# Single-pass products for twelve adjacency blocks, weights sent by head, and new instruction orders

### What does this kernel compute?

```python
# graph layer, on x' = layernorm(x), adj 2048 x 2048
neighbor_node_features = adj @ x'
neighbor_edge_features = einsum('ij,ji->i', adj, adj)[:, None]
x = x + concatenate((x', neighbor_node_features, neighbor_edge_features), 1) @ weight + bias
# attention layer, on layernorm(x): b=1, n=4 heads, e=4 experts, d=32
sx = einsum('bsh,ndh->bnsd', x, hl_w) + hl_b
q = einsum('bnsd,neod->bneso', sx, wq); k, v = sx @ wk, sx @ wv
att = softmax(einsum('bnesd,bntd->bnest', q, k) * d ** 0.5 + causal)
out = einsum('bnest,bntd->bnesd', att, v)
# gate over experts, layernorm, fc1, relu, fc2, layernorm, gate over heads
```

### What does the change do?

The 12 blocks whose source tokens lie in an earlier group than the target, and which have no edge products, are split into a high part, rounded to float32r by ScalarE, and the rest, by GpSimd; the normed tokens are split in the same way, once for each of three groups. Their product is then three float32r matmuls for each tile (high by high, high by low, low by high) in place of one float32 matmul. The parts lie in space of keys and queries that is used later. Six weight matrices that are block diagonal come as their 32 x 32 blocks and are laid out whole on the chip; the rows of ones of the last group's keys come by a small DMA after the last split block. Buffers of the tail are carved out of `xn` and `strips`. All priorities in `RANKS` and `BUMPS` are new (about 400 numbers, shown by one line), with some estimated durations.

```diff
+BY_HEAD = ("k", "v", "q", "fc1", "fc2", "centre")
+BY_HEAD_AT = dict(zip(BY_HEAD, (0, 1, 2, NE + 2, NE + 3, NE + 4)))
+N_BY_HEAD = NE + 5
...
+SPLIT = [n for n, (g, first) in enumerate(LOADS) if first // GT < g]
+PARTS_RING = 2
...
+def freed(n):
+
+    return low_of(n) if n in SPLIT else acc_of(n)
...
-    "warm": (43.46, 60.3, -113.64, 83.44), "key_ones": (586.94, 284.34, 148.09, 453.74), "masks": (105.86, 1, 1, 1),
...
+    "a_high": (1, -47.11, -12.77, -109.36), "a_low": (1, -109.78, 95.69, -51.06), "a_low_v": (1, 1, 1, 1),
...
-MB = 3.5
+MB = 3.3
...
-        add(("key_ones", h), "ACT", 1.9, [("key_ones", h - 1)] if h else [])
+        add(("key_ones", h), "ACT", 1.45, [("key_ones", h - 1)] if h else [])
     add(("masks",), "ACT", 0.43, [("rest_w",)])
+    add(("expand",), "ACT", 1.9, [("rest_w",)])
...
+    for q in range(NG - 1):
+        add(("x_high", q), "ACT", 0.62, [("xn", q), ("xn_b", q)])
+        add(("x_low", q), "POOL", 1.5, [("x_high", q)], shared=True)
+    for k, n in enumerate(SPLIT):
+        after = [("block", n)] + ([acc_of(SPLIT[k - PARTS_RING])] if k >= PARTS_RING else [])
+        after += [("key_ones", NH - 1)] + ([("a_high", SPLIT[k - 1])] if k else [])
+        add(("a_high", n), "ACT", 1.0, after)
+        if n in LOW_VECTOR:
+            add(low_of(n), "DVE", 1.25, [("a_high", n)] + ([low_of(SPLIT[k - 1])] if k else []), shared=2)
+        else:
+            add(low_of(n), "POOL", 2.4, [("a_high", n)] + ([low_of(SPLIT[k - 1])] if k else []), shared=True)
+    add(("late_ones",), "SP", 0.0, [acc_of(SPLIT[-1])])
     for n, (g, first) in enumerate(LOADS):
...
-        add(acc_of(n), "PE", (8 * GW, 0.02), after, claim=ACC_BANK[g] if acc_of(n)[2] == 0 else None)
+        if n in SPLIT:
+            after += [low_of(n), ("x_low", first // GT)]
...
+        x_parts = sb("x_parts", [P, 2, (NG - 1) * GT, H], F32R)
+        a_part = sb("a_part", [P, BLOCK_TILES, GW], F32R)
...
+        def parts_of(k):
+
+            if k % PARTS_RING:
+                return keys[:, 0:2, GW * LATE:S], keys[:, 2:4, GW * LATE:S]
+            return queries[:, LATE].rearrange("p (a h) i e q -> p a (h i e q)", a=2), a_part[:]
...
+                    sp.dma_start(compact(), a["weights_by_head"]).then_inc(by_head_in, 16)
...
-                        sp.wait_ge(s["acc"], nth(*acc_of(n - BLOCK_RING)))
+                        before = freed(n - BLOCK_RING)
+                        sp.wait_ge(s[before[0]], nth(*before))
...
+                elif kind == "late_ones":
+                    sp.wait_ge(s["acc"], nth(*acc_of(SPLIT[-1])))
+                    sp.wait_ge(s["key_ones"], NH)
+                    sp.dma_start(keys[KR:KR + 4, :, GW * LATE:S].bitcast(F32), keys[KR:KR + 4, :, 0:GW].bitcast(F32)).then_inc(ones_in, 16)
...
+            pool.memset(whole[:], 0.0).then_inc(consts, 1)
...
+                elif kind == "x_low":
+                    q = name[1]
+                    pool.wait_ge(s["x_high"], nth("x_high", q))
+                    pool.tensor_tensor(x_parts[:, 1, tiles(q), :], xn[:, tiles(q), :], x_parts[:, 0, tiles(q), :].bitcast(F32), ALU.subtract
+                                       ).then_inc(s["x_low"], 1)
+                elif kind == "a_low":
+                    n = name[1]
+                    high, low = parts_of(SPLIT.index(n))
+                    pool.wait_ge(s["a_high"], nth("a_high", n))
+                    pool.tensor_tensor(low, blocks[:, n % BLOCK_RING, :, :], high.bitcast(F32), ALU.subtract).then_inc(s["a_low"], 1)
...
-                    act.activation(keys[KR:KR + 4, h, :].rearrange("r (b c) -> r b c", c=P),
-                                   ones[KR:KR + 4, :].unsqueeze(1).to_broadcast([4, NT, P]), ACT.Copy).then_inc(s["key_ones"], 1)
+                    act.activation(keys[KR:KR + 4, h, 0:GW * LATE].rearrange("r (b c) -> r b c", c=P),
+                                   ones[KR:KR + 4, :].unsqueeze(1).to_broadcast([4, GT * LATE, P]), ACT.Copy).then_inc(s["key_ones"], 1)
...
+                elif kind == "expand":
+                    act.wait_ge(consts, 4)
+                    act.wait_ge(by_head_in, 16)
+                    for h in range(NH):
+                        rows = slice(D * h, D * h + D)
+                        last = act.activation(whole[rows, :, rows], compact()[rows], ACT.Copy)
+                    last.then_inc(s["expand"], 1)
+                elif kind == "x_high":
+                    q = name[1]
+                    act.wait_ge(s["xn"], nth("xn", q))
+                    act.wait_ge(s["xn_b"], nth("xn_b", q))
+                    act.activation(x_parts[:, 0, tiles(q), :], xn[:, tiles(q), :], ACT.Copy).then_inc(s["x_high"], 1)
+                elif kind == "a_high":
+                    n = name[1]
+                    k = SPLIT.index(n)
+                    act.wait_ge(block_in[n % BLOCK_RING], 16 * (n // BLOCK_RING + 1))
+                    act.wait_ge(s["key_ones"], NH)
+                    if k >= PARTS_RING:
+                        act.wait_ge(s["acc"], nth(*acc_of(SPLIT[k - PARTS_RING])))
+                    act.activation(parts_of(k)[0], blocks[:, n % BLOCK_RING, :, :], ACT.Copy).then_inc(s["a_high"], 1)
...
+                    if n in SPLIT:
+                        pe.wait_ge(s[low_of(n)[0]], nth(*low_of(n)))
+                        pe.wait_ge(s["x_low"], nth("x_low", first // GT))
                     for j in range(BLOCK_TILES):
-                        last = pe.matmul(bank[:], xn[:, first + j, :], blocks[:, n % BLOCK_RING, j, :],
-                                         start=i == 0 and j == 0, stop=i == BLOCKS - 1 and j == BLOCK_TILES - 1)
+                        opens, closes = i == 0 and j == 0, i == BLOCKS - 1 and j == BLOCK_TILES - 1
+                        if n in SPLIT:
+                            high, low = (part[:, j] for part in parts_of(SPLIT.index(n)))
+                            pe.matmul(bank[:], x_parts[:, 0, first + j, :], high, start=opens, stop=False)
+                            pe.matmul(bank[:], x_parts[:, 0, first + j, :], low, start=False, stop=False)
+                            last = pe.matmul(bank[:], x_parts[:, 1, first + j, :], high, start=False, stop=closes)
+                        else:
+                            last = pe.matmul(bank[:], xn[:, first + j, :], blocks[:, n % BLOCK_RING, j, :], start=opens, stop=closes)
```

More of the change, by code:

```diff
@@ L203 @@
[L203 to L214, removed]
@@ new lines @@
+    "xnT": (67.65, 545.7, 102.57, 297.21), "zero": (-236.14, 446.53, -12.67, -356.22),
+    "cols": (351.87, -330.03, -277.77, 70.31), "edge_sum": (-225.48, -15.2, 297.74, 400.16),
+    "nbr": (-212.58, -214.21, 45.67, 69.66), "base": (-80.23, 2475.3, -5.45, -48.65),
+    "edge_w": (-459.95, -295.8, -33.82, 105.65), "group": (63.15, -335.02, -170.14, 36.09),
[4 rows of a table added]
+    "sxT": (240.56, 405.98, -150.72, -5.44), "keys": (-531.75, -188.36, -240.83, -40.7),
+    "queries": (412.3, -15.89, -309.96, 357.51), "hi_k": (-288.16, 520.73, 96.93, -22.95),
@@ new lines @@
+    "lo_k": (525.95, -2260.73, 770.3, 287.99), "hi_q": (376.63, 191.48, 113.8, -29.74),
+    "lo_q": (-97.76, -1281.61, 85.55, 36.86), "values": (-101.69, -56.52, 167.74, 961.16),
+    "v": (111.57, 129.63, -487.53, 239.07), "own": (280.79, -481.86, -245.23, 61.81),
+    "own_back": (-84.69, -337.76, 128.55, 45.24), "acc": (-374.55, 82.04, 585.16, 1697.24),
+    "edge": (-94.94, -226.54, 45.4, -236.04), "col_sum": (35.87, -404.45, 12.48, 96.25),
+    "chunk": (-287.89, -628.94, 429.42, -95.02), "cmax": (187.51, -113.1, 156.61, -70.25),
@@ L236 @@
 BUMPS = {
[L237 to L244, removed]
+    ("warm", 8): 10.3, ("base", 0): -104.8, ("hi_q", 0, 2): 277.2, ("lo_k", 0, 3): 85.9, ("xn", 1): 139.2,
+    ("base", 1): 97.8, ("hi_q", 1, 3): 21.7, ("edge_sum", 2): 152.9, ("xn2T", 2): -23.4, ("features", 2): -160.5,
+    ("v", 2): -2.9, ("xnT", 3): -27.3, ("edge_sum", 3): -205.2, ("features", 3): -127.0, ("queries", 3): -103.4,
+    ("lo_k", 3, 2): 65.8, ("hi_k", 3, 3): 1657.6, ("values", 3): 103.5, ("a_low", 20): 149.1, ("acc", 0, 7): -19.2,
+    ("acc", 1, 2): 52.1, ("acc", 1, 6): -129.9, ("acc", 2, 0): -10.5, ("acc", 2, 5): -123.4, ("acc", 3, 5): 43.7,
+    ("edge", 0, 11): 61.3, ("edge", 1, 4): 59.7, ("edge", 1, 6): -40.7, ("edge", 1, 9): 12.0, ("col_sum", 1, 2): 44.3,
+    ("chunk", 0): -116.5, ("chunk", 4): 1.3, ("chunk", 19): 84.2, ("turn_max", 1, 0): 78.6, ("cmax", 25): -179.5,
+    ("chunk", 30): -37.1, ("cmax", 35): 148.6, ("chunk", 37): 1456.2, ("cmax", 38): 83.1, ("chunk", 44): 40.4,
+    ("chunk", 48): -116.4, ("cmax", 56): -65.8, ("cmax", 62): -93.2, ("cmax", 68): -167.6, ("chunk", 69): 45.6,
+    ("chunk", 74): 140.3, ("cmax", 78): 71.4, ("exp", 23): -70.0, ("scores", 46): -93.2, ("scores", 51): 180.1,
+    ("scores", 54): 265.1, ("scores", 75): -167.0, ("add_pair", 6): -168.0, ("add_quad", 5): 38.3,
+    ("gate_g",): -165.0, ("fc1", 0): -58.2, ("early", 1): 210.9, ("fc2", 1): -49.1, ("fc_m", 1): -7.5,
 }
@@ L291, in tasks @@
```

(55 more changed lines are left out.)

109 lines of the change are left out of this document (65 added, 44 removed), and 22 rows, old and new, of the table RANKS.

### Where does the old version spend its time?

One profiled execution on the slowest core, in us unless ns is written; L12 is line 12 of the kernel. 1 busy time (PEld: TensorE's weight loads), 2 busy tenths in 40 slices (PEclk: granted clock), 3 DMA queues, 4 the chain that ended last, 5 costly groups with the idle time before them and its releaser, 6 DMA issues.

```text
span 213.9 us, 4045 instructions; the slowest of 8 cores (211.8 to 213.9 us)
## 1 busy us (share of the span) xinstructions
PE 200.1 (94%) x1355; PEld 118.6 (55%) x1355; DVE 155.0 (72%) x441; ACT 111.7 (52%) x235; POOL 41.6 (19%) x41
## 2 busy tenths in 40 slices
PE   5699799999999999999999999999999999999970
PEld 2244244655346556486555775757677776576440
DVE  2459983493868782679868888898778686996744
ACT  8932121243771348923359745799484679442111
POOL 3004330010000000300000307560596920000000
PEclk9999999999999999999999999999799999999996
DMA  5999999999999997860000000000000000000000
GB/s 130 300 306 323 338 339 327 264 327 338 345 333 327 308 286 238 221 228 18 3 0 2 0 9 12 5 0 0 3 0 3 2 3 0 3 3 15 0 0 12
DMA packets 10564, 28.72 MB, mean 134 GB/s; under 512 B 1200, under 2 KB 2096, under 8 KB 10544
## 3 DMA queue, kind: packets, MB, share of 16 engines
q1 hardware_dynamic: 10544, 28.46, 41.9%
HBM read 28.19 MB, written 0.26 MB: 133 GB/s over the span
## 4 chain that ended last, share of the span: by engine, by line
PE 77%; DVE 10%; DMA 5%; issue 3%; ACT 2%; SPq 2%; DVEq 0%; ACTq 0%
PE bank_A L1342 21%; PE bank_O L1455 6%; DMA strips<-adj_rows 5%; PE bank_S L1421 4%; PE bank_E L1356 4%; PE bank_A L1442 3%; PE bank_E L1442 3%; PE bank_O L1471 3%; PE bank_S L1442 2%; PE bank_A L1421 2%; PE bank_M L1421 2%; PE bank_M L1372 2%; DVE probs L803 2%; PE bank_M L1364 2%; PE bank_M L1455 1%
## 5 line engine op out<-in xcount | busy, mean ns | idle before, releaser
L1342 PE MATMUL bank_A<-blocks,xn 128*128 128x512 f32 x128 | 61.0, 599 | 1.7 <-DVE xn L922 1.7
L1342 PEld LDWEIGHTS bank_A<-blocks,xn 128*128 128x128 f32 x128 | 22.7, 190 | 23.0 <-issue 22.2
L803 POOL TENSOR_TENSOR probs<-probs 128x768 f32<-128x768 f32 (+3 forms) x12 | 18.5, 1550 | 86.8 <-PE bank_O L1455 86.2
L994 DVE TENSOR_REDUCE chunk_max<-bank_S 128x1 f32<-128x512 f32 (+1 forms) x39 | 24.4, 625 | 9.4 <-PE bank_S L1421 9.1
L1421 PE MATMUL bank_S<-keys,queries 96*128 96x512 f32 (+1 forms) x39 | 19.0, 486 | 0.0
L945 DVE CUSTOM_DVE_ANT_0 strips<-strips,blocks 128x512 f32<-128x512 f32 (+3 forms) x24 | 14.3, 605 | 2.9 <-DMA strips<-adj_rows 2.6
L803 POOL TENSOR_TENSOR blocks<-blocks 128x1024 f32<-128x1024 f32 x6 | 14.2, 2379 | 9.4 <-PE bank_O L1455 8.8
L1310 PE MATMUL bank_S<-ident_bf 128*128 128x512 bf16 x48 | 13.2, 419 | 2.2 <-POOL ident_bf L865 2.2
L1225 ACT ACTIVATE keys<-bank_S 32x512 fp32r<-32x512 f32 x24 | 14.1, 589 | 1.4 <-PE bank_S L1393 1.0
L994 DVE TENSOR_REDUCE chunk_max<-bank_A 128x1 f32<-128x512 f32 (+1 forms) x20 | 12.4, 630 | 2.6 <-PE bank_A L1421 2.4
L945 DVE CUSTOM_DVE_ANT_0 probs<-probs,blocks 128x512 f32<-128x512 f32 (+3 forms) x16 | 11.7, 757 | 1.3 <-DMA probs<-adj_rows 1.2
(11 more groups left out here) (291 smaller groups left out, 415.4 us busy)
## 6 DMA issues: line engine op xcount, KB each, us to landing
blocks<-adj_turned SPq DMA_DIRECT2D x32, 512.0 KB, 13.8
strips<-adj_rows SPq DMA_DIRECT2D x12, 256.0 KB, 13.3
probs<-adj_rows SPq DMA_DIRECT2D x12, 256.0 KB, 14.3
strips<-adj_diagonal SPq DMA_DIRECT2D x3, 640.0 KB, 7.9
x<-x_tokens SPq DMA_DIRECT2D x4, 256.0 KB, 10.1
pack<-weights SPq DMA_DIRECT2D x1, 837.5 KB, 17.5
probs<-adj_diagonal SPq DMA_DIRECT2D x1, 640.0 KB, 14.7
pack<-weights SPq DMA_DIRECT2D x1, 320.0 KB, 11.7
```

The source lines that it names most:

```text
L803: last = engine.tensor_tensor(total, total, prob_view(other, strip, many), ALU.add)
L994: dve.reduce_max(chunk_max[:, g, 2 * h + half, c:c + 1], bank_of("chunk", i)[:, 0:cols], AX).then_inc(s["cmax"], 1)
L1342: last = pe.matmul(bank[:], xn[:, first + j, :], blocks[:, n % BLOCK_RING, j, :], start=i == 0 and j == 0, stop=i == BLOCKS - 1 and j == B ...
```

### What were the times without the change?

| | us |
|---|---|
| median of 3 runs (lowest to highest) | 215.69 (214.73 to 216.01) |
| the profiled execution's own time | 215.65 |
| its span, slowest core (spans of the 8 cores) | 213.9 (211.8 to 213.9) |
| TensorE matmul busy | 200.1 (94%) |
| VectorE busy | 155.0 (72%) |
| ScalarE busy | 111.7 (52%) |
| GpSimd busy | 41.6 (19%) |

### Faster or slower?

The edit saved 0.74% of the run time.

The changed kernel takes 214.71 us (median of 20 runs, 213.31 to 218.36) against 215.90 us before (20 runs, 214.73 to 217.02). The ratio is 0.9926, with a 95% interval of 0.9908 to 0.9943: 1.6 us less, where 3.4 us were forecast. Two later comparisons gave 0.999 (0.9952 to 1.0028) and 0.9955 (0.9926 to 0.9985).

What follows compares the result with a forecast made beforehand. The prediction took TensorE to bound the kernel where the change acts, busy without a gap from 60 to 120 us; twelve blocks at 0.28 us save 3.4 us, other terms zero: 215.7 less 3.4 is 212.3 us, range 209.5 to 216.5.

Steps and rivals of the forecast that it cites:

- The saving on TensorE: Blocks at 60 to 120 us: six single passes (1.44 us) replace four float32 records (1.72 us); twelve blocks give 3.4 us.
- What it adds lies off the path if the orders are right: GpSimd's subtractions, ScalarE's twelve copies (some 1 us each) and VectorE's work fit into idle time, costing the path nothing.
- GpSimd's 29 us for twelve blocks: Twelve subtractions, priced by a same-size sum of 2.379 us, on GpSimd, all but empty between 60 and 120 us.
- scenario of a slower kernel: GpSimd's subtractions slow VectorE, or copy and subtraction hold back products and loads: 218 us; slower by over 1%: chance 0.11.
- ready or nearly so: Matmuls following the split blocks on TensorE, busy without a gap, barely wait, so most of 3.4 us reaches the end.
- The other half of that scenario: Copy-subtraction chain, over 3.4 us per block in two buffers, delays products and loads; TensorE waits about 0.5 us per block.
- Start and tail at zero: Replanned orders may give or cost a microsecond or two in start and tail; the trace cannot price it, taken as zero.

### Why was the prediction wrong?

The forecast was 212.3 us, 3.4 us less than before; the kernel took 214.71 us, and the comparison gives a ratio of 0.9926 (0.9908 to 0.9943), 1.6 us less, where the forecast was 212.3 / 215.7 = 0.984. The direction was right and the size was twice too large. The main cause is that GpSimd's subtractions, put beside the path at no cost, hold up VectorE: they cost an undisturbed core (one with a mean granted clock of at least 0.9885) 1.55 us.

**The saving on TensorE: right, and a little larger.** The forecast took 0.28 us for each of twelve blocks, 3.4 us, by 1.72 us for a float32 block and 0.24 us for a single pass. The trace after shows six passes of 0.23 us. With one float32 product of the high parts put back in the same places and the same order, an undisturbed core took 214.1 us (two executions) in place of 210.25 us: the passes are worth 3.85 us, slightly more than forecast, and nearly all of the 0.34 us that each block saves by the trace reaches the end. The Trainium skill, "FP8 and Floating Point Precision", section "TensorE Precision Notes", says that a true FP32 product takes 4 passes through the array, high and low parts crossed; this case's trace agrees in kind, with 0.86 us for a float32 product of 512 columns against 0.23 us for one pass.

**"What it adds lies off the path if the orders are right": this step failed.** It counted GpSimd's 29 us for twelve blocks (leaving out three subtractions of tokens, 1.3 us each) and VectorE's idle time one by one, and found room for both. What they do to each other it left to its scenario of a slower kernel, which it priced at 218 us. The truth lay between. While GpSimd subtracts, VectorE's operations with two inputs in SBUF stand still. An edge product of 0.69 us took 2.84 us, an operation on 4 elements of each partition 2.30 in place of 0.15 us, four bias sums 2.96 in place of 1.95 us, and the layer norm that TensorE's next product needs stood behind them. With the fifteen subtractions cut to a few columns (the low parts are left out), and passes, copies and order kept, an undisturbed core took 210.0 us against 211.55 us for the changed kernel and 213.2 us before, on one chip: the subtractions cost 1.55 us, and without them the gain is 3.2 us, close to the forecast. TensorE's idle time ahead of the second group's norm product (it turns the normed tokens there), 0.3 to 1.5 us on seven of eight cores, was gone in that run; the forecast had called the matmuls that follow ready or nearly so, and this one was not.

The other half of that scenario, products and loads held back by the chain of copy and subtraction, did not come: no TensorE wait of 0.2 us or more ends with a subtraction, and although the block loads wait 4.0 to 5.6 us for them, TensorE is busy without a gap from 80 to 96 us. A second estimate is smaller: with float32 products, leaving out copies and subtractions together saved 0.95 us. In that pair TensorE, slower by the passes, was idle at the norm product on one of eight cores only, for 0.2 us, which fits the smaller price; but with so few executions the difference of 0.6 us is within the noise, and its origin is open.

The Trainium skill, "SBUF — State Buffer", section "Who interferes with whom", says that a VectorE instruction with two SBUF inputs contends with a GpSimd instruction that reads SBUF, and of the ports that the two engines share, that whoever issues first has them for the whole instruction while the other is blocked. The trace agrees: the edge product, the operation on 4 elements and the bias sums have two SBUF inputs each, while a maximum over scores in PSUM kept its 0.39 us during a subtraction.

**Start and tail at zero: the start costs, but not by itself.** The forecast took nothing for the new orders at the start and in the tail. The first group's product with the weights starts 0.8 us later (38.44 against 37.66 us, medians of 8 cores). Moving the three early subtractions of tokens behind 43 us brought it forward by 0.7 to 0.9 us, leaving out nine filler products of TensorE at 30.5 us brought it forward by 1.3 us, and neither moved the end measurably. With the moved subtractions the lead turned into idle time of TensorE near 77 us, 0.4 to 1.6 us on seven of eight cores, because VectorE is held again near 72 us until GpSimd is done. Mending one of several holds showed nothing; taking all away showed 1.55 us. With orders and packed weights kept but neither passes nor split work, an undisturbed core took 213.15 us against 212.5 us before, so the new orders are no gain for the old work, although the first group's product starts earlier there (36.91 us) than before (37.66 us); which of their parts costs those 0.65 us was not tried.

**What the forecast did not have: the slowest core.** It went by one path. The slowest of 8 cores lies 2.13 us above the median core after the change and 1.47 us before, so 0.66 us of what a typical core gains is not in the metric. The size varies by chip: 1.4 us on the one with 2.83 against 1.40 us, where the whole gain was hidden (a ratio of 0.999), and 0.7 us on another. By their mean granted clock, 40% of the cores show one short stretch at 1.2 GHz ahead of the tail in place of 33%, and 11% a longer or second one in place of nearly none. Four filler products on TensorE near 143 us cut the share of such cores to 15 of 72, but gained nothing: an undisturbed core took 1.1 us more than with the moved subtractions on the same chip, and the slowest core still lay 1.69 us above the median core. There it lay 1.68 us above both before and with the moved subtractions, with falls on 61 of 184 and 51 of 96 cores. So what makes the wider spread on the other chips is open.

The account, by the runs of one chip: 212.5 us before, 0.65 for the orders, less 3.8 to 3.9 for the passes, plus 0.95 for the split work, is 210.3 us for an undisturbed core. Of these 2.2 us the slowest core gives back 0.66 us, by the mean over the chips.

### What carries over to other kernels?

Two engines with idle time each are not yet room for a new task: ask whether the new GpSimd operation reads SBUF while VectorE reads two SBUF operands, and price the hold by the full length of the GpSimd operation, above all where a short VectorE operation on the path can fall behind it. When a gain is lost in several places, an experiment that mends one shows nothing if a later one absorbs the lead; take the suspected cost away everywhere at once. And where the metric is the slowest of 8 cores, compare the spread among cores as well as one core's path.

### What did the runs show of the hardware?

- Back-to-back float32r passes of 128 rows by 512 columns follow each other every 0.23 us, also where the weights change from one pass to the next.
- Two GpSimd operations in a row can hold two VectorE operations in a row: an edge product began at 71.02 us and ended at 72.71 us, 0.55 us after GpSimd's first subtraction, and an operation on 4 elements of each partition began at 72.64 us and ended at 74.94 us, with GpSimd's second subtraction (72.12 to 74.92 us). That second subtraction took 2.80 in place of 2.36 us, so the edge product went ahead of it.
- TensorE's clock fell to 1.2 GHz near 148 us (granted clock 0.50 over 4 us) though TensorE counts as busy for 3.95 of the 4 us ahead of it. That stretch has many small matmuls, some of 16 columns; with four more products of 512 columns in it, 15 of 72 cores showed a fall, against 51 of 96 in a kernel without them on the same chip.
- The same kernel's undisturbed core took 212.5 us on one chip and 213.3 us on another: ratios may be compared between chips, spans not.
